# A DLRM kernel with a compressed interaction network: kept relus of two layers stacked on partitions, and the second tower layer turned round

### What is the reference?

```python
e = jnp.stack([tbl_0[ids[:, 0]], ..., tbl_31[ids[:, 31]]], axis=1)    # (1024, 32 fields, 16)
x0 = xk = e
outs = []
for W in (W0, W1, W2):                                 # 64 outputs k in each layer
    xk = relu(einsum('bmd,bhd,mhk->bkd', x0, xk, W))
    outs.append(sum(xk, axis=2))                       # over d
h = concatenate(outs + [dense_ctx], axis=1)            # 3 * 64 + 16 columns
h = maximum(h @ W_top1 + b_top1, 0.0)                  # 512
h = maximum(h @ W_top2 + b_top2, 0.0)                  # 256
y = h @ W_top3                                         # (1024, 1)
```

### What does the change do?

Layers 1 and 2 of one unit are kept in one tile of 128 partitions x 512 columns, layer 1 on the upper 64 partitions and layer 2 on the lower 64, each written by two ScalarE instructions of 64 x 256. One VectorE sum serves both, and `z` then has the two layers on partitions, as `w_top1` has their rows, so that the early tower has one matmul for each of four output tiles. Layer 3 keeps its form under names of its own. The tower's second layer takes `h_1` as the stationary operand and `w_top2` as the moving one, so that samples are on partitions; its bias is a matmul of a row of ones with `b_2`, and one VectorE instruction makes relu, the product with `w_top3` (loaded to all partitions) and the sum over columns. The output goes out from 128 partitions.

```diff
--- before.py
+++ after.py
@@ -20,7 +20,7 @@
 BASE_ROW = M - 1
 RING = 12
 POOL_SLOTS = 3
-KEPT = 4
+KEPT = 2
 WARM = (7, 12, 8)
 BURSTS = (6, 11, 13)
 ACCS = 3
@@ -80,6 +80,7 @@
 AT = {stage: s for s, stage in enumerate(STAGES)}
 X_AT = {stage: i for i, stage in enumerate([o for o in STAGES if o[0] < 3])}
 BEGAN = list(dict.fromkeys(piece[:2] for piece in PIECES))
+KEPT_AT = {stage: sum((o[0] < 3) == (stage[0] < 3) for o in STAGES[:s]) + 1 for s, stage in enumerate(STAGES)}
 ACC = {stage: n % ACCS for n, stage in enumerate(BEGAN)}
 
 
@@ -180,23 +181,27 @@
         for stage in STAGES:
             if stage[0] < 3 and stage[1] >= 2:
                 x_pool[stage] = x_pool[stage[0], stage[1] - 2]
-        relu_out = sb("relu_out", [P, KEPT, H])
-        z = sb("z", [P, 3, B])
+        relu_out = sb("relu_out", [P, KEPT, N])
+        relu_last = sb("relu_last", [P, KEPT, H])
+        z = sb("z", [P, B])
+        z_last = sb("z_last", [P, B])
         w_1 = sb("w_1", [P, G, K])
         w_1b = sb("w_1b", [P, G, K])
         w_sq = sb("w_sq", [M, K])
         w_2 = sb("w_2", [P, T, K])
         w_3 = sb("w_3", [P, T, K])
-        w_top1 = sb("w_top1", [P, 3, H1])
+        w_top1 = sb("w_top1", [P, H1])
+        w_last = sb("w_last", [P, H1])
         w_dense = sb("w_dense", [D, H1])
         dense = sb("dense", [D, B])
         w_top2 = sb("w_top2", [P, H1T, H2])
-        w_top3 = sb("w_top3", [P, H2T])
+        w_top3 = sb("w_top3", [B, H2])
         b_1 = sb("b_1", [P, H1T])
-        b_2 = sb("b_2", [P, H2T])
+        b_2 = sb("b_2", [1, H2])
+        ones = sb("ones", [1, B])
         h_1 = sb("h_1", [P, H1T, B])
-        h_2 = sb("h_2", [P, H2T, B])
-        y = sb("y", [1, B])
+        h_2 = sb("h_2", [B, H2])
+        y = sb("y", [B, 1])
 
         def tiles(u, t, n):
 
@@ -212,8 +217,7 @@
         found = [a[:, :] for a in acc] + bank[0:3]
 
         h1_sums = [bank[i][:, 0:B] for i in (0, 1, 3, 4)]
-        h2_sums = [acc[i][:, 0:B] for i in (0, 1)]
-        y_sum = bank[2][0:1, 0:B]
+        h2_sum = acc[0][:, 0:H2]
 
         ids_in, consts_in, weights_in = sem("ids_in"), sem("consts_in"), sem("weights_in")
         small_tables_in = [sem(f"small_tables_in{i}") for i in range(len(TABLE_PARTS))]
@@ -237,9 +241,9 @@
         square_ready, square_free = sem("square_ready"), sem("square_free")
         x_ready, x_pool_ready = sem("x_ready"), sem("x_pool_ready")
         kept, summed = sem("kept"), sem("summed")
+        kept_last, summed_last = sem("kept_last"), sem("summed_last")
         h1_mm, h1_by_act, h1_by_dve = sem("h1_mm"), sem("h1_by_act"), sem("h1_by_dve")
-        h2_mm, h2_out = sem("h2_mm"), sem("h2_out")
-        y_mm, y_out = sem("y_mm"), sem("y_out")
+        h2_mm, y_out, ones_ready = sem("h2_mm"), sem("y_out"), sem("ones_ready")
 
         def loaded(u, t):
 
@@ -299,14 +303,15 @@
             sp.wait_ge(square_ready, 1)
             for t, count in LOADS:
                 load(3, t, count)
+            sp.dma_start(w_top1[:, :], wt1[0:2 * K, :]).then_inc(tower_in, 16)
             for half in range(2):
                 own = slice(K * half, K * half + K)
-                sp.dma_start(w_top1[own, :, :], wt1[0:3 * K, :].rearrange("(l k) n -> k l n", k=K)).then_inc(tower_in, 16)
+                sp.dma_start(w_last[own, :], wt1[2 * K:3 * K, :]).then_inc(tower_in, 16)
             sp.dma_start(w_dense[:, :], wt1[3 * K:3 * K + D, :]).then_inc(tower_in, 16)
             sp.dma_start(dense[:, :], dense_t).then_inc(tower_in, 16)
             sp.dma_start(w_top2[:, :, :], wt2.rearrange("(s p) n -> p s n", p=P)).then_inc(tower_in, 16)
             sp.wait_ge(y_out, 1)
-            sp.dma_start(out.rearrange("b o -> o b"), y[:, :]).then_inc(stored, 16)
+            sp.dma_start(out, y[:, :]).then_inc(stored, 16)
             sp.wait_ge(stored, 16)
 
         @block.gpsimd
@@ -386,12 +391,18 @@
             def sum_d(s):
 
                 layer, u = STAGES[s]
-                dve.wait_ge(kept, s + 1)
-                nc.vector.tensor_reduce(z[:, layer - 1, u * S:(u + 1) * S],
-                                        relu_out[:, s % KEPT, :].rearrange("p (d s) -> p s d", s=S),
-                                        axis=AX.X, op=ALU.add).then_inc(summed, 1)
+                own = slice(u * S, (u + 1) * S)
+                if layer == 2:
+                    dve.wait_ge(kept, KEPT_AT[2, u])
+                    nc.vector.tensor_reduce(z[:, own], relu_out[:, u % KEPT, :].rearrange("p (d s) -> p s d", s=S),
+                                            axis=AX.X, op=ALU.add).then_inc(summed, 1)
+                elif layer == 3:
+                    dve.wait_ge(kept_last, u + 1)
+                    nc.vector.tensor_reduce(z_last[:, own], relu_last[:, u % KEPT, :].rearrange("p (d s) -> p s d", s=S),
+                                            axis=AX.X, op=ALU.add).then_inc(summed_last, 1)
 
             nc.vector.memset(zeros[:, :], 0.0).then_inc(zeros_ready, 1)
+            nc.vector.memset(ones[:, :], 1.0).then_inc(ones_ready, 1)
             dve.wait_ge(ids_in, 16)
             dve.wait_ge(rulers_in, 16)
             for kind in range(2):
@@ -459,6 +470,9 @@
                 dve.wait_ge(h1_mm, t + 1)
                 nc.vector.tensor_scalar(h_1[:, t, :], h1_sums[t], b_1[:, t:t + 1], 0.0,
                                         ALU.add, ALU.max).then_inc(h1_by_dve, 1)
+            dve.wait_ge(h2_mm, 1)
+            nc.vector.scalar_tensor_tensor(h_2[:, :], h2_sum, 0.0, w_top3[:, :], ALU.max, ALU.mult,
+                                           accum_out=y[:, :]).then_inc(y_out, 1)
 
         @block.scalar
         def _(act):
@@ -499,17 +513,26 @@
                     on_both_halves(x_pool[layer, u]).then_inc(x_pool_ready, 1)
                     act.wait_ge(x_pool_ready, X_AT[layer, u] + 1)
                     nc.scalar.activation(x[layer, u], x_pool[layer, u][:, :], ACT.Copy).then_inc(x_ready, 1)
-                if s >= KEPT:
-                    act.wait_ge(summed, s - KEPT + 1)
-                nc.scalar.activation(relu_out[:, s % KEPT, :], src, ACT.Relu).then_inc(kept, 1)
+                if layer == 3:
+                    if u >= KEPT:
+                        act.wait_ge(summed_last, u - KEPT + 1)
+                    nc.scalar.activation(relu_last[:, u % KEPT, :], src, ACT.Relu).then_inc(kept_last, 1)
+                else:
+                    if u >= KEPT:
+                        act.wait_ge(summed, u - KEPT + 1)
+                    for blk in range(2):
+                        last = nc.scalar.activation(
+                            relu_out[K * (layer - 1):K * layer, u % KEPT, blk * H:(blk + 1) * H],
+                            src[K * blk:K * blk + K, :], ACT.Relu)
+                    last.then_inc(kept, 1)
 
             act.dma_start(consts_sb[:, :], consts).then_inc(rulers_in, 16)
             act.dma_start(w_1[:, :, :], w1a).then_inc(consts_in, 16)
             act.dma_start(w_1b[:, :, :], w1b).then_inc(consts_in, 16)
             act.dma_start(w_sq[:, :], wsq).then_inc(consts_in, 16)
             act.dma_start(b_1[:, :], bt1.rearrange("(t p) -> p t", p=P), allow_slow_non_contiguous=True).then_inc(small_in, 16)
-            act.dma_start(b_2[:, :], bt2.rearrange("(t p) -> p t", p=P), allow_slow_non_contiguous=True).then_inc(small_in, 16)
-            act.dma_start(w_top3[:, :], wt3.rearrange("(t p) o -> p (t o)", p=P), allow_slow_non_contiguous=True).then_inc(small_in, 16)
+            act.dma_start(b_2[:, :], bt2.rearrange("(o n) -> o n", o=1)).then_inc(small_in, 16)
+            act.dma_start(w_top3[:, :], wt3.rearrange("n o -> o n").to_broadcast([B, H2])).then_inc(small_in, 16)
 
             def take(t):
 
@@ -545,11 +568,6 @@
             for t in range(0, H1T, 2):
                 act.wait_ge(h1_mm, t + 1)
                 nc.scalar.activation(h_1[:, t, :], h1_sums[t], ACT.Relu, bias=b_1[:, t:t + 1]).then_inc(h1_by_act, 1)
-            for t in range(H2T):
-                act.wait_ge(h2_mm, t + 1)
-                nc.scalar.activation(h_2[:, t, :], h2_sums[t], ACT.Relu, bias=b_2[:, t:t + 1]).then_inc(h2_out, 1)
-            act.wait_ge(y_mm, 1)
-            nc.scalar.activation(y[:, :], y_sum, ACT.Copy).then_inc(y_out, 1)
 
         @block.tensor
         def _(pe):
@@ -587,7 +605,8 @@
                 whole = items(layer, u)
                 if todo[0] == whole[0] and acc_before((layer, u)):
 
-                    pe.wait_ge(kept, AT[acc_before((layer, u))] + 1)
+                    owner = acc_before((layer, u))
+                    pe.wait_ge(kept if owner[0] < 3 else kept_last, KEPT_AT[owner])
                 for kind, i in todo:
                     first_item, last_item = (kind, i) == whole[0], (kind, i) == whole[-1]
                     if kind == "pool":
@@ -608,12 +627,10 @@
 
             def tower_early():
 
-                pe.wait_ge(tower_in, 80)
-                pe.wait_ge(summed, AT[2, V - 1] + 1)
+                pe.wait_ge(tower_in, 96)
```

(28 more changed lines are left out.)

### Where does the old version spend its time?

One profiled execution on the slowest core, in us unless ns is written; L12 is line 12 of the kernel. 1 busy time (PEld: TensorE's weight loads), 2 busy tenths in 40 slices (PEclk: granted clock), 3 DMA queues, 4 the chain that ended last, 5 costly groups with the idle time before them and its releaser, 6 DMA issues.

```text
span 113.6 us, 1935 instructions; the slowest of 8 cores (111.9 to 113.6 us)
## 1 busy us (share of the span) xinstructions
PE 96.6 (85%) x745; PEld 57.9 (51%) x745; DVE 85.6 (75%) x115; ACT 40.1 (35%) x97; POOL 62.4 (55%) x57
## 2 busy tenths in 40 slices
PE   5949800496999999789999969999969999999993
PEld 2549700131343466256666346666435666558690
DVE  0787896055848992899999699999599999991220
ACT  0310000015759844990101990300994009300132
POOL 0776077600004970399990199992086998893000
PEclk9985996569999999999999999999999999999999
DMA  2896693008499999999999999999700000000000
GB/s 29 142 289 144 133 268 130 6 3 208 110 192 307 309 335 311 263 327 316 329 349 254 317 306 340 299 199 171 155 27 0 0 6 0 0 0 0 6 0 0
DMA packets 7035, 18.68 MB, mean 164 GB/s; under 512 B 2177, under 2 KB 3170, under 8 KB 5874
## 3 DMA queue, kind: packets, MB, share of 16 engines
q1 hardware_dynamic: 5058, 18.14, 57.1%
q10 hardware_dynamic: 1552, 0.31, 1.9%
q0 software_dynamic: 416, 0.11, 1.3%
HBM read 17.97 MB, written 0.59 MB: 163 GB/s over the span
## 4 chain that ended last, share of the span: by engine, by line
PE 35%; issue 28%; POOL 24%; DVE 5%; ACT 4%; DMA 2%; DVEq 0%; POOLq 0%
PE acc L580 20%; POOL prod_pool L321 19%; POOL spread L329 5%; PE acc L574 4%; PE bank L628 3%; DMA spread<-table,ids_sb 2%; DVE spread L344 2%; PE bank L616 2%; PE acc L680 2%; PE bank L574 2%; ACT x_pool L491 1%; ACT bank L491 1%; PE bank L673 1%; PE bank L670 1%; PE bank L622 1%
## 5 line engine op out<-in xcount | busy, mean ns | idle before, releaser
L321 POOL TENSOR_TENSOR prod_pool<-spread,x_pool 128x512 f32<-128x512 f32 x40 | 49.8, 1285 | 31.0 <-ACT x_pool L491 30.1
L381 DVE TENSOR_TENSOR prod<-spread,bank 128x1024 f32<-128x1024 f32 (+1 forms) x66 | 61.0, 992 | 7.0 <-ACT bank L491 5.3
L580 PE MATMUL acc<-prod,w 128*64 128x256 f32 x416 | 54.0, 382 | 0.6 <-DVE prod L381 0.4
L580 PEld LDWEIGHTS acc<-prod,w 128*64 128x64 f32 x416 | 28.7, 137 | 18.0 <-issue 3.5
L580 PE MATMUL acc<-prod_pool,w 128*64 128x256 f32 x160 | 24.5, 384 | 3.0 <-POOL prod_pool L321 2.9
L329 POOL DMA_INDIRECT spread<-table,ids_sb x13 | 12.4, 956 | 9.6 <-PE bank L574 3.5
L491 ACT ACTIVATE bank<-acc 64x256 f32<-64x256 f32 x24 | 8.6, 357 | 25.2 <-PE acc L580 25.0
L580 PEld LDWEIGHTS acc<-prod_pool,w 128*64 128x64 f32 x160 | 10.5, 136 | 10.6 <-POOL prod_pool L321 6.5
L628 PE MATMUL bank<-zeros 128*128 128x512 bf16 x19 | 7.6, 579 | 8.8 <-DMA spread<-table,ids_sb 7.6
L491 ACT ACTIVATE x_pool<-acc 64x256 f32<-64x256 f32 x32 | 12.1, 378 | 0.4
L504 ACT ACTIVATE relu_out<-acc 128x256 f32<-128x256 f32 x12 | 4.6, 385 | 17.4 <-PE acc L580 17.1
(11 more groups left out here) (48 smaller groups left out, 48.7 us busy)
## 6 DMA issues: line engine op xcount, KB each, us to landing
spread<-x_scratch SPq DMA_DIRECT2D x9, 1024.0 KB, 18.7
spread<-x_scratch SPq DMA_DIRECT2D x6, 512.0 KB, 12.9
w<-w SPq DMA_DIRECT2D x2, 512.0 KB
first<-x_scratch SPq DMA_DIRECT2D x3, 256.0 KB, 17.3
w_top<-wt SPq DMA_DIRECT2D x2, 384.0 KB, 21.7
x_scratch<-xt SPq DMA_DIRECT2D x3, 192.0 KB, 2.6
spread<-small SPq DMA_DIRECT2D x2, 256.0 KB
w_top<-wt SPq DMA_DIRECT2D x1, 512.0 KB, 23.5
```

Of the source, the lines that this page charges most:

```text
L321: nc.gpsimd.tensor_tensor(prod_pool[:, k % POOL_SLOTS, :], tiles(u, t, 1)[:, 0, :], x_pool[layer - 1, u][:, :], ALU.mult).then_inc(pool_re ...
L381: nc.vector.tensor_tensor(prod[:, at * N:(at + count) * N].rearrange("p (t n) -> p t n", n=N), tiles(u, t, count), other.rearrange("p (a n ...
L580: last = nc.tensor.matmul(to[K * blk:K * blk + K, :], w, moving[:, blk * H:(blk + 1) * H], start=start, stop=stop)
```

### How long did it take before?

| what | before |
|---|---|
| median of 3 runs | 114.69 us (114.52 to 115.32) |
| profiled execution, its time | 115.38 us |
| its span, slowest core (core 2) | 113.6 us (cores 111.9 to 113.6) |
| TensorE matmul busy | 96.6 us (85%), 745 instructions |
| VectorE busy | 85.6 us (75%), 115 instructions |
| GpSimd busy | 62.4 us (55%), 57 instructions |
| ScalarE busy | 40.1 us (35%), 97 instructions |
| chain that ended last | PE 35%, issue 28%, POOL 24%, DVE 5%, ACT 4%, DMA 2% |

### What did the forecast say?

The prediction took the end to move with TensorE's work ahead of the last layer-3 stage and the tower behind it: 114.7 - 1.0 - 1.5 + 0.3 + 0.1 + 0.4 = 113.0 us, between 112.0 and 114.3.

### Faster or slower?

New time over old: 1.062, so slower.

The changed kernel takes 122.62 us as a median of 5 runs (121.24 to 124.87), the kernel before 114.55 us on the same chip. The ratio is 1.062, 95% interval 1.056 to 1.067: slower by 6%, where 113.0 us had been forecast. The ratio leaves out two of the five runs (124.72 and 124.87 us) that were in a slower state, which runs of the kernel before show too; most runs of the first four experiments were in it, so beside their medians stand the spans of the cores whose mean granted clock was 0.94 of full speed or more.

What follows compares the result with a forecast made beforehand.

Steps and rivals of the forecast that it cites:

- storing 128 separate words: Store of the result at the end: 128 words instead of one row, allowed 0.4 us more, with no row pricing it.
- The strongest way to the other side: All eight stages' extra 0.36 us reaches GpSimd's waits (2.9 us), store doubles its 1.5 us: near 116.5 us; slower 0.05.
- The second tower layer: Tower's end: 3.10 us to y's copy becomes 1.6 us, with eight passes about 1.0 us; gain 1.5 us.
- The bias matmul: In front of the last tower step: added cost 0.1 us.
- The relus: Layers 1 and 2: two half-height relus, 0.73 us for 0.38; at start and before last layer-1 x, 0.3 us together.
- The early tower: TensorE, ahead of the tower's end: sixteen passes in 1.98 us become eight, so about 1.0 us goes.
- The one VectorE sum: VectorE: one sum over 512 elements costs nearly the two sums of 0.60 us it replaces; little gained.

Runs made afterwards that it cites:

- the first four experiments: Changed kernel storing one row 121.79 us, 32 words 123.08, one row with w_top3 loaded later 119.86; kernel before storing words 125.53; kernel before 119.55.

### Why was the prediction wrong?

**The store: the step that decided.** The prediction put 0.4 us on storing 128 separate words where one row had been stored, without a row that priced it. The store took 8.0 us from its issue to the end against 1.5 us, so this term was 6.5 us. Main cause of the slower time: the kernel ends only when the store's 128 four-byte writes to HBM have landed, 7.6 us after its issue, though their packets pass within 0.24 us. The kernel before with only its y turned and stored as words lost 6.0 us (125.53 against 119.55 us); the changed kernel with one row stored again was back at 1.5 us from issue to end; with 32 words instead of 128 it was 3.6 us. The strongest way to the other side had the store at double its 1.5 us, 3.0 us, and even that was far too small. Nothing follows the store, so all of its time is added to the end, and its size, 0.5 KB both times, says nothing of that time. Why a word costs so much no run here shows.

The Trainium skill, "DMA: Bandwidth & Descriptors", section "Specifications", states that transfers under 512 bytes are done as read-modify-write (read, changed and written back). That these 128 words were, no run here shows; that one row of 512 bytes and 128 words of 4 bytes differ by 6.5 us, the runs do show.

**The loads at the start: a term left out.** The prediction said nothing of w_top3, which now goes to all 128 partitions, 128 KB from one row of 1 KB, among the first loads. On the eight cores the last small table landed 1.9 us later in the median, and the transpose that begins the interaction started at 24.6 instead of 22.6 us; on the core with the longest span that was 1.2 us. With y stored as one row, moving this load alone behind the tower's other small loads brought the transposes back (22.6 us in the median of the cores, 23.4 us before the move), and the time fell by 1.9 us in the medians (121.79 to 119.86 us), by 0.7 us in the median span of the cores whose TensorE was granted 0.94 or more of its full clock. So the load is the cause of the late start, and its price lies between about 0.7 and 1.9 us. Added alone to the kernel before, where it stands behind other small transfers, it gave no certain loss (ratio 1.003, 0.998 to 1.008).

**The second tower layer: a wrong price.** Sixteen passes of 128 columns became eight of 256, and the prediction let each new pass cost what an old one had, 1.0 us in all. They took 1.86 us against 1.98: 0.23 us each against 0.12. Time went with the columns, so turning the layer saved nothing there. What it did save is the end of the chain, a relu, a third matmul and a copy for one VectorE instruction of 0.42 us: from the layer's start to y 2.30 us passed instead of 3.10, a gain of 0.8 us where 1.5 us had been put. The bias matmul took 0.43 us of the chain, not 0.1; it too has passes of 256 columns, two of 0.22 us each.

**The relus: right mechanism, too small.** Two doubled relus were named as reaching the path, 0.3 us together because TensorE's queue would hide part. Nothing was hidden: GpSimd's products started about 0.37 us later after each of the two, and the early tower 0.8 us later, counted from the transpose.

**What held.** The early tower fell by 0.9 us (1.98 to 1.09), against 1.0 forecast. The one VectorE sum of 512 elements takes 1.04 us for two of 0.60 us. Stacking and the halved early tower cancel: that half of the change alone ran at 0.9996 of the kernel before (0.9947 to 1.0046), as +0.8 and -0.9 us would have it.

The misses add up on the traced core: store 6.1 us, start 1.2, tower layer 0.7, relus 0.5, bias 0.3 and early tower 0.1 make 8.9 us, which lead from the 1.7 us of gain that were forecast to the 7.2 us of loss in the traces.

### What carries over to other kernels?

Count the separate writes of the last store, not its bytes: here it paid to turn a result that lay one word to a partition into a row by a small matmul and a copy (0.83 us) before it went to HBM (6.5 us less). Try a load that copies one small row to many partitions behind the transfers that the start waits for: among the first loads it put the start off by 0.8 to 2.1 us in the medians of three traces, beside 22.6 us without it. Exchanging stationary and moving operands halved the instructions, but a float32 pass took 0.12 us with 128 columns and 0.23 us with 256, so the layer itself cost the same.

### What did the runs show of the hardware that was not expected?

- 128 words of 4 bytes to HBM were seen as packets for one slice of 0.24 us, but landed 7.6 us after the issue; 32 words ended after about 3.6 us, a row of 512 bytes after 1.5 us.
- A float32 matmul record of 256 columns took 0.23 us with all 128 columns of weights (1.86 us for 8), but 0.114 us where each pair of matmuls fills two halves of 64 (4.11 us for 36, in the contraction of the products). The second price does not hold for a full-width stationary operand.
